# A recurrent graph layer on one core: where the state is turned, where it is kept, and where the normalisations stand

**Profile.** How to read it: one execution, slowest core, us unless ns; L and a number is a source line. 1 busy time by engine, 2 the same in 40 slices (tenths; PEclk the granted TensorE clock), 3 DMA queues, 4 the chain that set the end, 5 groups by cost and what they waited for, 6 DMA issues and landing times. The chain is left out here.

```text
span 1668.4 us, 38929 instructions
## 1 busy us (share of the span) xinstructions
PE 1314.6 (79%) x9473; PEld 1033.6 (62%) x9474; DVE 999.1 (60%) x3296; ACT 786.4 (47%) x1865; POOL 774.5 (46%) x950
## 2 busy tenths in 40 slices
PE   4999999999920999999489888988881299999930
PEld 1777777777720899988245555545441299999930
DVE  3477877878652566655267677767764244444445
ACT  3566666666520333333255555555541155555520
POOL 3136656566666455555000534354445445555420
PEclk9999999999955999999699999999995599999975
DMA  5411111110001222222400101110000122222246
GB/s 152 136 30 37 46 32 45 32 45 19 24 30 44 71 78 79 78 76 74 151 26 26 39 28 44 45 39 29 20 19 31 46 66 66 66 68 66 67 125 201
DMA packets 114877, 99.83 MB, mean 60 GB/s; under 512 B 16736, under 2 KB 103296, under 8 KB 114816
## 3 DMA queue, kind: packets, MB, share of 16 engines
q1 hardware_dynamic: 82832, 47.58, 10.5%
q0 software_dynamic: 18336, 38.93, 7.1%
q10 hardware_dynamic: 13648, 12.58, 2.4%
HBM read 55.95 MB, written 43.09 MB: 59 GB/s over the span
## 5 line engine op out<-in xcount | busy, mean ns | idle before, releaser
L644 POOL DMA_INDIRECT pairs<-wide,x_tile x280 | 278.4, 994 | 262.4 <-DVE wide L1496 134.8
L613 POOL DMA_INDIRECT rows<-yg,slot_u x256 | 258.1, 1008 | 106.2 <-issue 66.8
L876 PE MATMUL ring<-wide 128*128 128x128 f32 x1680 | 237.8, 286 | 1.8
L887 PE MATMUL heads<-w_sb,wide 128*128 x1664 | 231.5, 276 | 0.4 <-DVE wide L1494 0.4
L876 PEld LDWEIGHTS ring<-wide 128*128 128x128 f32 x1680 | 207.5, 195 | 16.5 <-issue 7.3
L887 PEld LDWEIGHTS heads<-w_sb,wide 128*128 128x128 f32 x1664 | 208.2, 192 | 0.8 <-issue 0.8
L1471 DVE COPY wide<-w_sb 128x512 f32 x280 | 119.8, 428 | 143.2 <-issue 59.4
L1137 ACT ACTIVATE wide<-ring,c_cols 128x128 f32<-128x128 f32 x408 | 116.1, 369 | 88.0 <-PE ring L876 88.0
L866 PE MATMUL tp<-ident,x_tile 128*128 128x128 f32 x280 | 82.0, 293 | 89.5 <-DMA x_tile<-rows 85.7
L778 PE MATMUL heads<-values_all,wide 128*128 128x128 f32 x1024 | 143.4, 284 | 0.1
L778 PEld LDWEIGHTS heads<-values_all,wide 128*128 128x128 f32 x1024 | 126.0, 194 | 0.3 <-issue 0.3
(11 more groups left out here) (221 smaller groups left out, 2859.0 us busy)
## 6 DMA issues: line engine op xcount, KB each, us to landing
x_tile<-rows SPq DMA_DIRECT2D x280, 66.0 KB, 1.8
wide<-pairs SPq DMA_DIRECT2D x16, 512.0 KB, 3.9
wide<-pairs ACTq DMA_DIRECT2D x16, 512.0 KB, 4.4
pairs<-wide,x_tile POOLq DMA_INDIRECT x280, 2.3
xs<-in_x_dram SPq DMA_DIRECT2D x16, 256.0 KB, 2.8
adj_in<-in_adj_dram SPq DMA_DIRECT2D x16, 256.0 KB, 3.3
w_sb<-in_L_ffn_w_dram SPq DMA_DIRECT2D x2, 2048.0 KB, 13.9
rows<-yg,slot_u POOLq DMA_INDIRECT x256, 2.3
```

What stands on the lines that cost most here:

```text
L613: pool.indirect_dma_start(rows[layer], bass.IndirectOffsetOnAxis(ap=slot_u[:, G.b, q, k:k + 1], axis=0), yg[:, G.b, q, k, :], None).then_i ...
L644: pool.indirect_dma_start(results[k], bass.IndirectOffsetOnAxis(ap=x_tile[:, a.m, D:D + 1].bitcast(U32), axis=0), y_tile[:, a.m % 4, :], N ...
L876: ins = pe.matmul(bank[:, c * P:(c + 1) * P], w_now[:, a.m % 2, c * P:(c + 1) * P], xT_tile[:, a.m % 4, :], start=True, stop=True)
L887: ins = pe.matmul(bank, hidT[:, a.m % 4, c * P:(c + 1) * P], w_out[:, bass.ds(e, 1), c, :], start=(c == 0), stop=(c == C - 1))
```

**Timings so far.**

| what | value |
| --- | --- |
| time, median of three runs | 1668.27 us |
| the profiled execution, its own time | 1670.37 us |
| its span in the trace | 1668.4 us |
| TensorE busy over the span | 1314.6 us (79%) |
| VectorE, ScalarE, GpSimd busy | 999.1, 786.4, 774.5 us |
| recurrence: TensorE busy in each 50 us from 900 to 1200 us | 42.8 to 45.5 us |
| recurrence: VectorE busy in the same stretches | 35.2 to 38.4 us |
| recurrence: ScalarE busy in the same stretches | 26.3 to 29.3 us |
| first and last transpose of an old state | 861.2 and 1246.8 us |
| granted TensorE clock, 1000 to 1200 us | 1.00 |

**Reference program.**

```python
def _gru_cell(inp, h, w_ih, w_hh, b_ih, b_hh):
    gi = inp @ w_ih.T + b_ih
    gh = h @ w_hh.T + b_hh
    i_r, i_z, i_n = jnp.split(gi, 3, axis=-1)
    h_r, h_z, h_n = jnp.split(gh, 3, axis=-1)
    r = jax.nn.sigmoid(i_r + h_r)
    z = jax.nn.sigmoid(i_z + h_z)
    n = jnp.tanh(i_n + r * h_n)
    return (1.0 - z) * n + z * h

for i in range(3):                                # _L1_gnn_ref, A = (adj != 0)
    m = jnp.einsum('bnd,de->bne', h, weight[i])
    aggr = jnp.einsum('bst,bsd->btd', A, m)
    h = _gru_cell(aggr, h, w_ih, w_hh, b_ih, b_hh)

x = x + _L0_gnn_ref(_layernorm(x), adj, adj, ...)  # attention over edges
x = x + _L0_ffn_ref(_layernorm(x), ...)            # 16 experts, top 2
x = x + _L1_gnn_ref(_layernorm(x), adj, ...)       # the recurrence
x = x + _L1_ffn_ref(_layernorm(x), ...)            # 8 experts, top 2
```

**Patch.** The new rows are transposed earlier: those of the next step's group 0 in this step's last turn, those of group 1 in the first turn, half a step ahead. They are copied into a buffer of their own, `h_in`, which lies in a buffer that the attention stage used (`adj_in`), and the first layer reads its state there. The old state is transposed into the PSUM bank `tp`, behind the gate matmuls on the state, and VectorE adds it to the features from there; ScalarE's copy `back` is gone. The two normalisations on ScalarE are done in two halves at different places of the order, apart from that of the second group of each step (`normal_xn(R[1])`), which stays whole. The adjacency of each group is widened earlier, the gate's exponentials, transposes and logits of the gate move, and on VectorE the sums and moments for the next step are put in another order. `layer` is cut into parts with no change to its matmuls.

```diff
-        back = one(14)
+        h_in = adj_in[:, :, :, :].rearrange("p b q n -> p b (q n)").bitcast(F32)
...
+        def state_in(G, l):
+
+            return (hT if l else h_in)[:, G.b, :]
...
-            def turnover(R, C, L, b):
-
-                if C:
-                    G = C[b]
-                    pe.wait_ge(r_h[b], (G.u + 1) * LAYERS)
-                    for q in range(Q):
-                        ins = pe.transpose(heads[:, b, q * P:(q + 1) * P], hT[:, b, q * P:(q + 1) * P], ident[:, :])
-                    ins.then_inc(r_backp, 1)
-                if R:
-                    G = R[b]
-                    pe.wait_ge(r_xn, G.g + 1)
-                    for q in range(Q):
-                        ins = pe.transpose(heads[:, 1 - b, q * P:(q + 1) * P], xn[:, b, q, :], ident[:, :])
-                    ins.then_inc(r_yTp, 1)
-                    pe.wait_ge(r_h0, G.g + 1)
-
-            def layer(G, l):
+            def new_state(G):
+
+                pe.wait_ge(r_xn, G.g + 1)
+                for q in range(Q):
+                    ins = pe.transpose(heads[:, G.b, q * P:(q + 1) * P], xn[:, G.b, q, :], ident[:, :])
+                ins.then_inc(r_yTp, 1)
+
+            def old_state(G):
+
+                pe.wait_ge(r_h[G.b], (G.u + 1) * LAYERS)
+                if not early(G, 1):
+                    pe.wait_ge(r_back, G.g)
+                if G.b == 0 and not early(G, 2):
+                    pe.wait_ge(gates[1]["ranked"], G.g - 1)
+                for q in range(Q):
+                    ins = pe.transpose(tp[:, q * P:(q + 1) * P], hT[:, G.b, q * P:(q + 1) * P], ident[:, :])
+                ins.then_inc(r_backp, 1)
+
+            def layer_a(G, l):
                 n = turn(G, l)
                 first_one = isinstance(n, int) and n == 1
-                bank, state = heads[:, G.b, :], hT[:, G.b, :]
+                bank, state = heads[:, G.b, :], state_in(G, l)
                 if l:
                     pe.wait_ge(r_h[G.b], G.u * LAYERS + l)
+                else:
+                    pe.wait_ge(r_h0, G.g + 1)
...
+            def layer_b(G, l):
+                n = turn(G, l)
+                first_one = isinstance(n, int) and n == 1
                 if not first_one:
                     pe.wait_ge(r_t, n - 1)
-                pe.matmul(small[:, :], gru_wT[:, 1, 2, :], state, start=True, stop=True)
-
+                pe.matmul(small[:, :], gru_wT[:, 1, 2, :], state_in(G, l), start=True, stop=True)
+
+            def layer_c(G, l):
+                n = turn(G, l)
...
             def recurrence(R, N, C, L):
                 for l in range(LAYERS):
                     for b in range(2):
-                        if l == 0:
-                            turnover(R, C, L, b)
                         if R:
-                            layer(R[b], l)
-                        if l == 0 and b == 1 and L:
+                            layer_a(R[b], l)
+                        if R and l == 0 and b == 0:
+                            new_state(R[1])
+                        if N and l == 2 and b == 1:
+                            new_state(N[0])
+                        if C and l == 1 and b == 1:
+                            transpose_yg(C[0], 1)
+                        if C and l == 2 and b == 0:
+                            transpose_yg(C[1], 1)
+                        if R:
+                            layer_b(R[b], l)
+                        if C and l == 0:
+                            old_state(C[b])
+                        if R:
+                            layer_c(R[b], l)
+                        if L and l == 0 and b == 1:
+                            if C:
+                                pe.wait_ge(r_back, C[1].g + 1)
                             ranks(L[1], 1)
-                        if C and l == 1 and b == 0:
-                            transpose_yg(C[0], 1)
                         if C and l == 1 and b == 1:
                             logits(C[0], 1)
                         if C and l == 2 and b == 0:
-                            transpose_yg(C[1], 1)
+                            logits(C[1], 1)
                         if C and l == 2 and b == 1:
-                            logits(C[1], 1)
                             ranks(C[0], 1)
...
-            def normal_yg(G, k):
+            def normal_yg(G, k, qs=range(Q)):
...
+                for q in qs:
                     ins = act.activation(yg[:, G.b, q, :, 0:D], features(G)(q).rearrange("p (k f) -> p k f", k=1)
                                          .broadcast_to([P, 2, D]), ACT.Identity, scale=rstd3[:, q:q + 1],
                                          bias=shift3[:, q:q + 1])
-                ins.then_inc(gates[k]["y"], 1)
+                if Q - 1 in qs:
+                    ins.then_inc(gates[k]["y"], 1)
...
-            def layer(G, l):
+            def aggregate(G, l):
                 n = turn(G, l)
                 act.wait_ge(r_aggp, n)
                 act.copy(agg[:, G.b, :], heads[:, G.b, :]).then_inc(r_agg, 1)
+
+            def gate_rz(G, l):
+                n = turn(G, l)
                 act.wait_ge(r_rz, 2 * n - 1)
                 act.activation(gate_r[:, G.b, :], ring[:, 0, :], ACT.Sigmoid, bias=bias_rz[:, 0:1]).then_inc(r_sig, 1)
                 act.wait_ge(r_rz, 2 * n)
                 act.activation(gate_z[:, G.b, :], ring[:, 1, :], ACT.Sigmoid, bias=bias_rz[:, 1:2]).then_inc(r_sig, 1)
+
+            def candidate(G, l):
+                n = turn(G, l)
                 act.wait_ge(r_t, n)
                 act.activation(cand[:, G.b, :], cand[:, G.b, :], ACT.Tanh, bias=gru_b[:, 0, 2:3]).then_inc(r_n, 1)
-            def normal_xn(G):
-                act.wait_ge(n_shift, G.g + 1)
-                apart(act)
-                for q in range(Q):
+            def normal_xn(G, qs=range(Q)):
+                if 0 in qs:
+                    act.wait_ge(n_shift, G.g + 1)
+                    apart(act)
+                for q in qs:
                     ins = act.activation(xn[:, G.b, q, :], features(G)(q), ACT.Identity, scale=rstd[:, q:q + 1],
                                          bias=shift[:, q:q + 1])
-                ins.then_inc(r_xn, 1)
+                if Q - 1 in qs:
+                    ins.then_inc(r_xn, 1)
+
+            def new_state(G):
+
+                act.wait_ge(r_yTp, G.g + 1)
+                act.copy(h_in[:, G.b, :], heads[:, G.b, :]).then_inc(r_h0, 1)
+
+            def adjacency(G):
+
+                act.copy(by_graph(adj32[:, G.b, :]), graphs(edges, G.g)).then_inc(r_adj, 1)
             def recurrence(R, N, C, L):
+                one_half, other_half = range(Q // 2), range(Q // 2, Q)
                 for l in range(LAYERS):
                     for b in range(2):
-                        if C and l == 0:
-                            act.wait_ge(r_backp, C[b].g + 1)
-                            if not early(C[b], 1):
-                                act.wait_ge(r_back, C[b].g)
-                            act.copy(back[:, :], heads[:, b, :]).then_inc(r_backc, 1)
-                        if R and l == 0:
-                            G = R[b]
-                            act.wait_ge(r_yTp, G.g + 1)
-                            act.copy(hT[:, b, :], heads[:, 1 - b, :]).then_inc(r_h0, 1)
-                            act.copy(by_graph(adj32[:, b, :]), graphs(edges, G.g)).then_inc(r_adj, 1)
                         if R:
                             messages(R[b], l)
-
-                        if l == 0 and b == 0:
-                            if R:
-                                normal_xn(R[1])
-                            if L:
-                                gap_exp(L[0], 1)
-                        if l == 1 and b == 0:
-                            if L:
-                                gap_exp(L[1], 1)
-                            if C:
-                                normal_yg(C[0], 1)
+                        if R and l == 0 and b == 0:
+                            normal_xn(R[1])
+                        if C and l == 1 and b == 0:
+                            normal_yg(C[0], 1, one_half)
+                        if C and l == 2 and b == 0:
+                            normal_yg(C[1], 1, other_half)
+                        if N and l == 2 and b == 1:
+                            normal_xn(N[0], other_half)
+                        if R:
+                            aggregate(R[b], l)
+                        if R and l == 0 and b == 0:
+                            new_state(R[1])
+                        if N and l == 2 and b == 1:
+                            new_state(N[0])
                         if C and l == 1 and b == 1:
                             copy_ygT(C[0], 1)
                         if C and l == 2 and b == 0:
-                            normal_yg(C[1], 1)
-                        if l == 2 and b == 1:
-                            if N:
-                                normal_xn(N[0])
-                            if C:
-                                copy_ygT(C[1], 1)
```

(58 more changed lines are left out.)

**Predicted.** TensorE was taken to bound the recurrence, leaving only idle time to win: 6.0 us a step less 1.2 given back, 4.8 times eight steps, 38 us, so 1668 becomes 1630 us. Range 1615 to 1648 us, 8 times in 10.

**After the run.** Change in run time: +1.7%.

The changed kernel takes 1698.04 us (median of four runs, 1695.27 to 1702.24), beside 1669.76 us for the kernel before (median of four, one run more than in the table above): the ratio is 1.0172 with a 95% interval of 1.0145 to 1.0199. It is slower by 28 us where 38 us less were forecast. The profiled execution took 1696.88 us, its span in the trace is 1694.9 us.

The account below looks back on a forecast made before the run.

Parts of the forecast that it names:

- TensorE bounds the stage, and only its idle time can be won: Recurrence: TensorE is busy 43 to 45 us of every 50, no matmul goes; idle time is 6.8 us a step.
- The two waits for the copies of old state and new rows go, 3.5 us a step: First matmul of each group: waits of 1.82 and 1.70 us for ScalarE's copies out of PSUM go, 3.5 us a step.
- The wait behind the second group's normalisation shrinks from 1.3 to about 0.7 us: Wait of 1.30 us behind the second group's whole normalisation, freed of the exponential and adjacency widening: perhaps 0.6 us won.
- Half a normalisation fits under the gate matmuls, 1.9 us won in the fifth turn: Aggregate copy's 2.25 us wait: half the normalisation, 1.18 us, fits under two gate matmuls of 0.86 us each; 1.9 us won.
- VectorE gives 1.2 us a step back: Shorter step, VectorE slack of 1.3 us a turn, later moments, a half normalisation asked for earlier: 1.2 us a step lost.
- The half normalisation of the next first group: On ScalarE, asked for earlier, ahead of a tanh, while its moments come a turn later; within the 1.2 us taken off.
- The way that was named for ending slower: ScalarE waits on the next group's late scale ahead of the tanh: 7 us new waits a step, 1670 to 1675 us; slower 0.06.

**Why the prediction was wrong.**

The kernel got slower (1669.8 to 1698.0 us) because the new order asks in-order engines for data that is not there yet. The new rows of a step's second group are transposed in the middle of the first turn, while the chain that makes them (sums and moments on VectorE, the power on GpSimd, four passes on ScalarE) ends 15.5 us after the last turn's first matmul, hardly less than the 16.1 us of before. TensorE stood 4.2 to 4.4 us there in seven of the eight steps, and 3.1 to 3.7 us in the fifth turn of six, behind a tanh that ScalarE held back; behind such waits it ran at half clock. With VectorE's moments for that group moved ahead of the last turn's gate, and nothing else, the changed kernel took 1656.7 us, 46 us less by the ratio to the kernel before run beside it, and 1.0% below that kernel. That one chain is the main cause.

**TensorE bounds the stage, and only its idle time can be won.** The frame fitted the kernel before, whose mean granted clock was 1.00 from 860 to 1245 us. What it missed is that idle time also sets what a matmul costs. Idle time over the recurrence grew only from 48.6 to 52.6 us, but it lay in fewer and longer pieces, and the mean granted clock fell to 0.92: the same matmuls took 402.9 us instead of 379.7. The sum had no term for that. With the two waits filled with repeated matmuls the clock was 1.00 and the changed kernel 22 us faster (1679.9 us), although it did more. So of the 28 us lost about 23 are the clock and 4 more idle time.

**The two waits for the copies of old state and new rows go, 3.5 us a step.** They did: in the 300 us from 900 to 1200 us the group of first matmuls of a turn shows no idle time at all. But 3.0 us of the 3.5 came back as a longer wait in the middle of the first turn.

**The wait behind the second group's normalisation shrinks from 1.3 to about 0.7 us.** This is the step that failed. The wait was taken for a matter of ScalarE's work, with the exponential and the widening to be taken off it. It was the end of a chain: ScalarE itself sat idle 1.89 us for the scale before that normalisation. The 1.8 us at the copies had hidden the rest of it. As the first turn began 3.3 us earlier against the last turn, the wait grew by 3.0 us, to 4.3. With that group's rows normalised and transposed at the end of the first turn instead, the changed kernel took 1685.0 us, 18 us less by the ratios.

**Half a normalisation fits under the gate matmuls, 1.9 us won in the fifth turn.** The 1.9 us does not come out of the two figures that it was given from, 1.18 us for a half and 0.86 us for each of two matmuls, and the step failed in the same way. The scale of that group comes from GpSimd 3.5 to 3.8 us after the fifth turn begins, in both kernels, since GpSimd writes out eight blocks of rows first. Before, the tanh and the messages stood ahead of it on ScalarE; the change put a half of it ahead of both, ScalarE idled 4.7 us for it, and the wait went from 2.25 to 3.27 us. With that normalisation put back whole behind the messages, the changed kernel took 1683.9 us, 18 us less by the ratios.

**VectorE gives 1.2 us a step back.** Not by its load: in the changed kernel with both repairs, the moments first and the gate's normalisation whole, VectorE was busy 279 of 365 us and a step took 51.5 us. A smaller wait for it did come, and by a way that was not named: with the old state in `tp`, the ranking matmul that writes that bank next waits for VectorE's addition, 0.2 to 0.6 us a step (0.5 to 0.8 with both repairs). The half normalisation of the next first group, feared to be asked for too early, found its scale ready (ScalarE did not idle before it). The way that was named for ending slower, ScalarE in order ahead of a tanh on a late scale, is what happened in the fifth turn, for the gate's normalisation instead of the one named. Its time of 1670 to 1675 us lacked the half clock and the late rows.

With both repairs the changed kernel took 1644.6 us beside 1673.0 us for the kernel before, so 28 us of the forecast gain of 38 us are there once the data is ready where it is asked for. They need the change: the moments moved ahead in the kernel before, without it, made that kernel 18 to 20 us slower (1694.2 us), as the copies ahead of a group's first matmul stand there behind the tanh that they delay. How the 28 us divide over the parts of the change was not tried.

**What to carry to other kernels.**

When a wait is to be taken away, look at what the next wait's releaser was itself waiting for: the time from one anchor to the data (here 16 us from the last turn's first matmul) tells where a consumer may be put, and a consumer moved ahead of it only moves the wait. On an in-order engine, an early request for late data stops everything behind it, so put it behind the work that others wait for. And count idle time on TensorE by the length of its pieces as well as by its sum, as in this recurrence every wait of over 4 us and most of over 3 us were followed by matmuls at half the clock.

**What the runs showed of the hardware.**

The granted clock went with how the idle time was cut. From 860 to 1245 us the kernel before idled 47.1 us in waits of up to 2.25 us and had a mean granted clock of 1.00; the changed kernel idled 48.9 us in waits of up to 4.4 us and had 0.92. Behind such a wait matmuls took up to double time: five groups of them took 6.8 us (1015.21 to 1022.03) that take 3.9 us a turn later (1026.40 to 1030.30), 2.9 us lost.

The longer the wait, the more often the clock fell behind it, but no length seen parts the two cases. In the changed kernel, as it was and with the gate's normalisation put back whole, matmuls at half speed followed all fourteen waits of 4.2 to 4.4 us from 860 to 1245 us. With the moments first they followed four of six waits of 3.1 to 3.5 us, with both repairs one of six of 2.4 to 2.9 us, and in the kernel before one of six of 2.0 to 2.3 us. The fall can come a little behind the wait, as in the changed kernel behind one of 4.31 us, where the four transposes still take 0.66 us (1098.71) and the pair of matmuls next to them 1.61 us (1099.20).

Short waits close together did it too: with the second group's rows moved to the end of the first turn, waits of 1.97 and 0.7 to 0.9 us with 0.66 us of transposes between them were followed by half speed in four of seven steps.

Repeating matmuls whose result is thrown away, 6 us of them a step, made the changed kernel 22 us faster. VectorE's addition of the old state took 0.69 us from PSUM as it had from SBUF, so the addition itself cost no more without ScalarE's copy.
